# Fewer program blocks, full-row unread matmuls, and a shorter lead of the maxima over the scores

## The chip, the cores and the metric

One Trainium2 chip, all 8 cores; each core runs the same program on its own data (two cores share one of four sequences, and each writes half of its rows). The metric is the device time of the slowest core in microseconds. The engines are TensorE (PE), VectorE (DVE), ScalarE (ACT), GpSimd (POOL) and SyncE (SP, which here issues DMAs).

## The reference, cut to what matters

```python
x = x + attn_a(layernorm(x))     # 16 heads of 8, softmax(q k^T * s + phi_bias), out projection
x = x + ffn(layernorm(x))        # gates from the sequence mean mix 8 experts into W1, W2; gelu between
x = x + attn_b(layernorm(x))     # 16 heads of 64, l2-normed q and k, 2 null keys, ALiBi, causal
x = x + ffn(layernorm(x))
```

x is (4, 1024, 128) in float32. In attention a each head has rows of only 8 numbers, q and k are carried as three bf16 parts each, so a score matmul contracts 48 rows (51 with the three rows that subtract the row maximum before the exponential).

## The kernel before, in words

The program is a chain of blocks. In a block every engine has its own hand-written instruction list; engines meet by semaphores, and at a block's end they all wait for each other.

**project_a** (L72 to 280) normalizes x, makes q, k and v, splits them in three parts, stores the parts to DRAM and loads them back head by head. PE's last instruction there is the null-key matmul (L279); VectorE, ScalarE and the DMA queues work on after it.

**restart** (L2026) is a block of its own in which SP clears a stage's semaphores. It stands after project_a, after attend_a and after the first ffn.

**attend_a** (L774 to 1182) has 8 head pairs. A pair has 16 *steps*: two halves of 512 queries, each over 8 key blocks. Step g on TensorE: two scores (L1072, one per head, contraction 51 rows), two *max scores* of step u = g + LEAD (L1080, 48 rows), then the values of step g - LAG (L1136, float32, 128 rows). The two heads lie at partitions 0 and 64. ScalarE takes the exponential of each score (L979); VectorE reduces each pair of max scores to row maxima (L993); GpSimd multiplies the diagonal blocks (L927). psM (max scores) has 2 buffers and psS (scores) 3.

The row maxima of a half, 8 steps of u, go: most_of on VectorE (L1004), four small GpSimd operations (split_max, L912 to 918), a transpose on PE (turn_max, L1104), a copy on ScalarE (take_turned, L968), two DMAs of SP into three rows of q (L890), and the wait m_loaded at the first score of the half. `turn_behind` says behind which step the transpose stands:

```python
LEAD = 14
TURN = 4
def turn_behind(g):
    G, rest = divmod(g + TURN, KB)
    return G if rest == 0 and 0 < G < 2 * NPAIR else None
```

SP's list after these two DMAs is: wait m_loaded, load another pair (12 DMAs, even halves), prefetch constants. In steps 3 to 7 of a pair TensorE, ScalarE and GpSimd also take out the output of the pair before (L960, L932, turn_out L1111).

Before the first score, the lead loop does LEAD max scores; from the sixth on it adds two `keep_busy` matmuls (L1096) whose result nobody reads: 48 rows, bf16, 512 columns. More of these stand before the loop's end, in steps 1 to 3, in the last steps and at the stage's end.

**ffn** (L335 to 771) is used twice. PE (L604 on) turns the attention's output back (first use), computes gates, mixes the experts into mw1 and mw2 (`mix`, L670), then `up` (L682), gelu on ScalarE (L582) and `down` (L689). `unread` (L637) is a float32 matmul of 128 rows that nobody reads. SP loads tw1, tw2 and the weights of attention b at the start of the first ffn.

**attention b** (project_b, attend_b, out_b) follows, and then the second ffn.

Of the kernel before, what the change touches and what calls it, by code (L numbers as in the profile page):

```python
# [49 lines left out]


A_RUNS = [(5, 1), (3, 2), (0, 3)]

PROJECT_SEMS = ("x_loaded0 x_loaded1 w_loaded scaled var_ready std_ready xn_ready xn_turned xnT_copied qk_ready "
                "v_ready v_copied v_zeroed pos_loaded part1 rest_ready part2 part3q part3k step null_landed null_sq null_summed null_rooted stored0 "
# [14 lines left out]
def project_a(nc, t, d):  # L70


    with ExitStack() as c:
# [9 lines left out]
        xnT = sb("xnT", [P, L], F32)  # L83
# [4 lines left out]
        psT = ps("psT", [P, L], F32)  # L88
# [165 lines left out]
        @block.tensor  # L254
        def _(pe):
            m = nc.tensor

            def turn_xn(j):
                pe.wait_ge(s["xn_ready"], j + 1)
                for i in range(j * H, (j + 1) * H):  # L260
                    ins = m.transpose(psT[:, i * P:(i + 1) * P], xn[:, i, :], t["identf"][:])
                ins.then_inc(s["xn_turned"], 1)

            pe.wait_ge(s["w_loaded"], 32)
            turn_xn(0)
            turn_xn(1)
            pe.wait_ge(s["scaled"], 1)
            for j in range(2):
                pe.wait_ge(s["xnT_copied"], j + 1)
                for i in range(2):  # L270
                    m.matmul(psQK[i][:, cols(j)], wqkv[:, i * D:i * D + D], xnT[:, cols(j)], start=True, stop=True)\
                     .then_inc(s["qk_ready"], 1)
            for i in range(NT):
                ins = m.matmul(psV[:, i * P:(i + 1) * P], xnT[:, i * P:(i + 1) * P], wqkv[:, 2 * D:3 * D],
                               start=True, stop=True)
            ins.then_inc(s["v_ready"], 1)
            pe.wait_ge(s["null_sq"], 1)

            m.matmul(psT[:, 0:HB * NNULL], halves[:], sq[:].rearrange("p h n -> p (h n)"), start=True, stop=True)\  # L279
             .then_inc(s["null_summed"], 1)  # L280


class Steps:
# [34 lines left out]
def ffn(nc, t, d, to, name, project):  # L318
# [3 lines left out]
    with ExitStack() as c:  # L322
# [64 lines left out]
        with nc.Block() as block:  # L387
# [214 lines left out]
            def _(pe):  # L602
# [113 lines left out]
                        unread(2)  # L716
                unread(1)
                expert_gates()
                pe.wait_ge(s["mix_ready"], 1)
                mix(0, 0)  # L720
                gates()
                mix(0, 1)
                second_bias()
                if not project:
# [7 lines left out]
                if project:  # L732
                    up(1, 0)
                    up(1, 1)
                    pe.wait_ge(s["mw2_ready"], 2)
                    for i in range(H):
                        down(0, i)
                        if i % 2:
                            up(1, 2 + i // 2)
                else:  # L740
                    pe.wait_ge(s["gelu"], FB - 1)
                    unread(1)
                    pe.wait_ge(s["mw2_ready"], 2)
# [13 lines left out]
            @block.sync  # L757
            def _(sp):
                if project:
                    for n in ("tw1", "tw2"):  # L760
                        sp.dma_start(t[n][:], d[n]).then_inc(s[n + "_loaded"], 16)
                    for n in BIG:
                        sp.dma_start(t[n], d[n]).then_inc(s["also_loaded"], 16)
                    sp.wait_ge(s["also_loaded"], 16 * len(B_WEIGHTS))
                if to is not None:
                    out = to[0].rearrange("(t p) e -> p t e", p=P)
                    for j in range(2):

                        sp.wait_ge(s["x_done"], j + 1)
                        sp.dma_start(out[:, j * H // 2:(j + 1) * H // 2], piece(j)[0]).then_inc(s["stored"], 16)  # L770
                    sp.wait_ge(s["stored"], 32)


def attend_a(nc, t, d):  # L774
# [9 lines left out]
    KB = NT  # L784
    STEPS = 2 * KB
    TOTAL = NPAIR * STEPS
    LEAD = 14
    FIRST_TURN = 9
    TURN = 4
    OUT = 7  # L790
    LAG = 4
    RING = 8
    SPLIT = 9
    NULLS_AT = 7
    SPARE = 6
    SPARE_FROM = 5
    SPARE_EACH = 2

    def events(g):

# [31 lines left out]
    with ExitStack() as c:  # L832
# [217 lines left out]
        def _(pe):  # L1050
# [42 lines left out]
            def keep_busy(out, h, count=1):  # L1093

                for _ in range(count):
                    mm.matmul(out, head(q, qk_rows[h], h, 0, P), head(k, qk_rows[h], h, 0, 512), start=True, stop=True)  # L1096

            def turn_max(G):

                n = taken["turn", G]  # L1100
                pe.wait_ge(m_split, 5 * G + 5)
                if G > 0:
                    pe.wait_ge(exp_done, n - 2)
                mm.transpose(psS[n % 3][:, 0:P // 2].bitcast(BF16), mparts[:], t["identb"][:]).then_inc(s_ready, 1)  # L1104
# [34 lines left out]
                ins.then_inc(pv_done, 1)  # L1139

            pe.wait_ge(consts, 16 * A_CONSTS)
            for u in range(LEAD):
                free_for(u)
                max_score(u, 0)
                max_score(u, 1).then_inc(use_ready, 1)
                if u == FIRST_TURN:
                    turn_max(0)
                if u >= SPARE_FROM:
                    keep_busy(psS[2][:], 1, SPARE_EACH)
            keep_busy(psS[2][:], 1, SPARE)  # L1150
            last = number["out", NPAIR - 1]
            for g in range(TOTAL):
                u = g + LEAD
                for h in range(2):
                    score(g, h)
                    if u < TOTAL:
                        if h == 0:
                            free_for(u)
                        ins = max_score(u, 1 - h)
                        if h:  # L1160
                            ins.then_inc(use_ready, 1)
                    elif u >= TOTAL + 2:
                        if h == 0 and u == TOTAL + 2:
                            pe.wait_ge(use_done, last - 1)
                        keep_busy(psM[last % 2][:, (1 - h) * 512:(2 - h) * 512], 1 - h)
                if g >= LAG and (g < STEPS or g % STEPS != LAG):
                    if g >= STEPS and g % STEPS == LAG + 1:
                        values(g - LAG - 1)
                    values(g - LAG)
                elif g < LAG and g > 0:  # L1170
                    keep_busy(psO[:], 0, SPARE_EACH)
                if turn_behind(g) is not None:
                    turn_max(turn_behind(g))
                for kind, which in events(g):
                    if kind == "out":
                        turn_out(which)
            for g in range(TOTAL - LAG, TOTAL):
                values(g)
            pe.wait_ge(exp_done, len(scored))
            keep_busy(psS[0][:], 0, 4)  # L1180
            turn_out(NPAIR - 1)
            keep_busy(psS[0][:], 0, 8)

# [235 lines left out]
def project_b(nc, block, t, d, hf, last_out):  # L1421
# [19 lines left out]
    def _(sp):  # L1441
# [2 lines left out]
            sp.wait_ge(last["o_ready"], 2 * HALF)  # L1444

        if hf == 0:
            sp.dma_start(t["qb"][DB:B_M, :, :], d["b_qrows"].unsqueeze(1).broadcast_to([B_M - DB, HALF, L]))\
              .then_inc(s["rows"], 16)
        rows = d["b_krows"][hf]
# [573 lines left out]
        out.add(dve, 1)  # L2023


def restart(nc, *sems):  # L2026

    numbers = sorted(s.num for group in sems for s in group.values())

    starts = [n for n in numbers if n - 1 not in numbers]  # L2030
    ends = [n + 1 for n in numbers if n + 1 not in numbers]
    with nc.Block() as block:
        @block.sync
        def _(sp):
            for start, end in zip(starts, ends):
                sp.sem_clear(range(start, end))


def attention_b(nc, t, d):

    with ExitStack() as c:
# [41 lines left out]
def hybrid_layer(nc, d):  # L2083
    def sb(c, n, s, dt): return c.enter_context(nc.sbuf_tensor(n, s, dt))
    half = {"identh": F16, "upper": BF16, "lower": BF16}
    with ExitStack() as whole:
# [15 lines left out]
        with ExitStack() as first:  # L2102
# [3 lines left out]
            with ExitStack() as c:  # L2106
                t["sems_a"] = {n: c.enter_context(nc.semaphore("aa_" + n)) for n in A_SEMS}

                t["aa_vst"] = [x.rearrange("p (t h s e) -> p t h s e", t=NT, s=2, e=VW) for x in
                               (sb(c, "aa_vst", [P, 4096], F32)[:], big[:])]  # L2110
                t["aa_back"] = sb(c, "aa_back", [P, 512], F32)
                t["aa_pick"] = sb(c, "aa_pick", [P, 4 * VG], F32)
                t["aa_q"] = sb(c, "aa_q", [A_ODD + A_ROWS, HA // 2, L], BF16)
                t["aa_k"] = sb(c, "aa_k", [A_ODD + A_ROWS, HA // 2, L], BF16)
                t["aa_near"] = sb(c, "aa_near", [P, NT, P], F32)
                t["null_raw"] = sb(c, "null_raw", [T_M, HB, DB + 1], F32)
                t["null_split"] = sb(c, "null_split", [T_M, HB, DB + 1], F16)
                t["null_diag"] = sb(c, "null_diag", [T_M, NT], F32)
                with ExitStack() as p:
                    t["sems_p"] = {n: p.enter_context(nc.semaphore("pa_" + n)) for n in PROJECT_SEMS}  # L2120
                    project_a(nc, t, d)
                    restart(nc, t["sems_p"])
                attend_a(nc, t, d)
                restart(nc, t["sems_a"])
            with ExitStack() as c:
                t["tw1"], t["tw2"] = (sb(c, n, [P, NE, FF], F32) for n in ("tw1", "tw2"))
                ffn(nc, t, d, None, "f1", True)
            restart(nc, t["sems_f"])
        with ExitStack() as last:
            t["qa"], t["ka"] = (sb(last, "tb_" + n, [P, HALF, L], F16) for n in ("qa", "ka"))  # L2130

# [162 lines left out]
```

## Time and profile before

| | us |
|---|---|
| median of 3 runs | 601.59 |
| the three runs | 602.84, 591.78, 601.59 |
| the profiled execution's own time | 597.62 |
| its span on core 3, the slowest | 595.8 |
| spans of the 8 cores | 587.6 to 595.8 |
| PE busy on core 3 | 547.1 (92%) |
| DVE busy | 440.9 (74%) |
| ACT busy | 415.5 (70%) |

project_a lasts until about 25 us of the span, attend_a until 214.5, the first ffn until 264, attention b until 571, the second ffn to the end. All rows below are of core 3. A busy PE is not PE at full rate: the granted clock stands beside it, 1.00 being 2.4 GHz and 0.50 being 1.2 GHz. A float32 matmul has two records in the trace, and what one costs is read from the starts of consecutive ones.

### The profile page before, as it was taken

The numbers are of one execution on the slowest core, as the hardware profiler recorded it, in microseconds if no ns is written. First come the engines' busy times: TensorE is split into PE (matmuls) and PEld (weight loads), VectorE is DVE, ScalarE is ACT, GpSimd is POOL, SyncE is SP. The second block draws the span as 40 slices with busy tenths as digits, with TensorE's granted clock in tenths as the row PEclk, the third lists the DMA queues.
The fourth block names the chain that finished last, engine by engine and source line by source line (L and its number), as shares of the span: only waits on it lengthen the run. The fifth ranks groups of instructions, "written<-read, shape, count | busy, mean of one in ns | idle before, by whom it ended". The sixth has DMA issues, their size and how long they took to land. (4 is left out here: it accounts for less than half of the span.)

```text
span 595.8 us, 16580 instructions; the slowest of 8 cores (587.6 to 595.8 us)
## 1 busy us (share of the span) xinstructions
PE 547.1 (92%) x6585; PEld 348.0 (58%) x6585; DVE 440.9 (74%) x787; ACT 415.5 (70%) x821; POOL 279.5 (47%) x387
## 2 busy tenths in 40 slices
PE   4299999999999998999889999999979999999987
PEld 2133233333333345574447889998438788989864
DVE  4696999999998014259886888885997689987361
ACT  3506988998899813447664777888778298899742
POOL 5124556755674420108634555553773265666230
PEclk9655999999999989998786888888899799999999
DMA  4420201111201057013350000000245000000430
GB/s 122 141 52 23 59 21 53 54 53 43 64 3 43 3 147 277 2 32 66 93 133 21 3 3 3 3 4 7 59 100 131 20 4 4 3 4 4 152 133 18
DMA packets 30300, 32.16 MB, mean 54 GB/s; under 512 B 7309, under 2 KB 24983, under 8 KB 29599
## 3 DMA queue, kind: packets, MB, share of 16 engines
q1 hardware_dynamic: 30057, 30.91, 18.5%
q8 instruction: 53, 0.87, 0.6%
q10 hardware_dynamic: 168, 0.20, 0.1%
q14 instruction: 22, 0.18, 0.1%
HBM read 21.73 MB, written 1.84 MB: 40 GB/s over the span
## 5 line engine op out<-in xcount | busy, mean ns | idle before, releaser
L979 ACT ACTIVATE aa_prob<-aa_psS 128x512 f32<-128x512 f32 x256 | 139.0, 596 | 26.7 <-PE aa_psS L1072 23.9
L993 DVE TENSOR_REDUCE aa_mx<-aa_psM 128x2 f32<-128x1024 f32 x128 | 148.9, 1219 | 9.7 <-PE aa_psM L1080 9.1
L1837 ACT ACTIVATE tb_hi<-b_psS 128x512 f16<-128x512 f32 x144 | 87.1, 605 | 37.2 <-PE b_psS L1731 31.8
L1889 POOL TENSOR_TENSOR tb_lo<-tb_full,tb_hi 128x512 f16<-128x512 f32 x64 | 73.9, 1157 | 78.3 <-ACT tb_full L1837 77.9
L1380 DVE TENSOR_REDUCE tb_nm<-b_psM 128x1 f32<-128x512 f32 (+7 forms) x128 | 92.6, 753 | 16.0 <-PE b_psM L1357 13.7
L1730 PE MATMUL b_psS<-tb_qa,tb_ka 128*128 128x128 f16 x576 | 93.5, 230 | 1.4 <-DMA tb_qb<-tb_turned 0.4
L1731 PE MATMUL b_psS<-tb_qb,tb_kb 94*128 94x128 f16 x576 | 93.6, 231 | 0.0
L1080 PE MATMUL aa_psM<-aa_k,aa_q 48*128 48x512 bf16 x256 | 82.4, 420 | 11.6 <-DMA aa_k<-parts 9.1
L1072 PE MATMUL aa_psS<-aa_q,aa_k 51*128 51x512 bf16 x256 | 83.7, 396 | 4.3 <-ACT aa_prob L979 3.6
L1837 ACT ACTIVATE tb_full<-b_psS 128x512 f32<-128x512 f32 x144 | 87.0, 604 | 0.0
L1765 PE MATMUL b_psO<-tb_v,tb_hi 128*128 128x65 f16 x576 | 70.0, 199 | 0.9 <-POOL tb_lo L1889 0.9
L1910 DVE TENSOR_TENSOR tb_lo<-tb_full,tb_hi 128x512 f16<-128x512 f32 x80 | 56.1, 701 | 18.4 <-ACT tb_full L1837 17.0
L1767 PE MATMUL b_psO<-tb_v,tb_lo 128*128 128x65 f16 x576 | 69.7, 198 | 0.0
L1766 PE MATMUL b_psO<-tb_v,tb_hi 128*128 128x64 f16 x576 | 69.6, 197 | 0.0
L927 POOL TENSOR_TENSOR aa_prob<-aa_prob,aa_near 128x256 f32<-128x256 f32 x64 | 46.4, 730 | 41.1 <-ACT aa_prob L979 41.1
L1730 PEld LDWEIGHTS b_psS<-tb_qa,tb_ka 128*128 128x128 f16 x576 | 58.1, 103 | 3.3 <-ACT tb_full L1837 1.8
L1765 PEld LDWEIGHTS b_psO<-tb_v,tb_hi 128*128 128x128 f16 x576 | 56.9, 101 | 5.1 <-issue 1.1
L1731 PEld LDWEIGHTS b_psS<-tb_qb,tb_kb 94*128 94x128 f16 x576 | 59.5, 103 | 0.3 <-issue 0.3
L1766 PEld LDWEIGHTS b_psO<-tb_v,tb_hi 128*128 128x128 f16 x576 | 56.2, 101 | 1.1 <-issue 0.4
L1355 PE MATMUL b_psM<-tb_kc,tb_qb 91*128 91x512 f16 x192 | 55.0, 362 | 1.9 <-DVE tb_null L1315 0.8
L1767 PEld LDWEIGHTS b_psO<-tb_v,tb_lo 128*128 128x128 f16 x576 | 55.9, 100 | 0.0
L1072 PEld LDWEIGHTS aa_psS<-aa_q,aa_k 51*128 51x128 bf16 x256 | 17.4, 95 | 44.2 <-ACT aa_prob L979 37.4
(263 smaller groups left out, 1100.8 us busy)
## 6 DMA issues: line engine op xcount, KB each, us to landing
tw<-in_tw_dram SPq DMA_DIRECT2D x2, 2048.0 KB, 12.7
perm<-in_perm_dram SPq DMA_DIRECT2D x8, 256.0 KB, 3.0
tb_kb<-tb_ka SPq DMA_DIRECT2D x8, 256.0 KB, 3.8
tb_ka<-tb_ka SPq DMA_DIRECT2D x8, 256.0 KB, 3.7
tb_qa<-in_tw_dram SPq DMA_DIRECT2D x1, 2048.0 KB, 9.9
tb_ka<-in_tw_dram SPq DMA_DIRECT2D x1, 2048.0 KB, 15.0
parts<-pa_parts SPq DMA_DIRECT2D x3, 512.0 KB, 3.0
tb_qb<-tb_qa SPq DMA_DIRECT2D x6, 256.0 KB, 3.1
```

The lines of the kernel that those rows point to most:

```text
L979: nc.scalar.activation(prob[:, g % RING, h, :], psS[n % 3][:], ACT.Exp).then_inc(exp_done, 1)
L993: v.tensor_reduce(mx[:, part, :, tile], buffer_of(("max", u))[:].rearrange("p (h q) -> p h q", h=2), AX.X, ALU.max, negate=True).then_inc( ...
L1072: mm.matmul(psS[n % 3][:], head(k, rows[h], i * 2 + h, kb * P, (kb + 1) * P), head(q, rows[h], i * 2 + h, half * 512, half * 512 + 512), s ...
L1080: return mm.matmul(buffer_of(("max", u))[:, h * 512:h * 512 + 512], head(q, qk_rows[h], p * 2 + h, qb * P, (qb + 1) * P), head(k, qk_rows[ ...
L1380: ins = v.tensor_reduce(nm[:, q:q + 1], M[:, col:col + (q + 1) * P], AX.X, ALU.max, negate=True)
L1730: m.matmul(out, row("ka", P, n, *keys), row("qa", P, n, *queries), start=True, stop=False)
L1731: ins = m.matmul(out, row("kb", B_ROWS, n, *keys), row("qb", B_ROWS, n, *queries), start=False, stop=(q != kb))
L1765: m.matmul(out, hi[:, r, cols], v1, start=False, stop=False, skip_group_check=True)
L1766: m.matmul(out[:, 0:DB], hi[:, r, cols], v2, start=False, stop=False, skip_group_check=True)
L1767: ins = m.matmul(out, lo[:, r, cols], v1, start=False, stop=(q == kb), skip_group_check=True)
L1837: a.activation(to[:, r, :], psS[(par + u) % 2][:], ACT.Exp).then_inc(s["exp_done"], 1)
L1889: p.tensor_tensor(lo[:, r, :], full[:, r, :], hi[:, r, :], ALU.subtract).then_inc(s["lo_pool"], 1)
```

## The change

1. `restart` is no block of its own any more. The same semaphore clears stand at the head of SP's list in the first ffn (for project_a's and attend_a's) and in project_b (for the ffn's).
2. project_a: PE ends with 8 unread float32 matmuls of 128 rows and 512 columns.
3. attend_a: LEAD 14 to 12, TURN 4 to 3. The 48-row `keep_busy` before the last steps give way to `fill`: float32, 128 rows. Two of 512 columns before the first max score, one of 384 in each of the 12 lead steps, one of 256 in steps 1 to 3, three of 512 at the end. The bf16 ones beside the last scores stay.
4. ffn: `gates()` goes ahead of the wait for the mixer and of `mix(0, 0)`; in the first ffn the two late `up` of the second half stand behind down(0, 0) and down(0, 1), where they stood behind down(0, 1) and down(0, 3).

```diff
+A_UNREAD = 8
@@ project_a, tensor
             m.matmul(psT[:, 0:HB * NNULL], halves[:], ...).then_inc(s["null_summed"], 1)
+            for _ in range(A_UNREAD):
+                m.matmul(psT[:, 512:1024], t["identf"][:], xnT[:, 0:512], start=True, stop=True)
+def restart(sp, *sems):
...
+    for start, end in zip(starts, ends):
+        sp.sem_clear(range(start, end))
@@ ffn, tensor
                 expert_gates()
+                gates()
                 pe.wait_ge(s["mix_ready"], 1)
                 mix(0, 0)
-                gates()
                 mix(0, 1)
...
                         down(0, i)
-                        if i % 2:
-                            up(1, 2 + i // 2)
+                        if i < 2:
+                            up(1, 2 + i)
@@ ffn, sync
                 if project:
+                    restart(sp, t["sems_p"], t["sems_a"])
@@ attend_a
-    LEAD = 14
+    LEAD = 12
-    TURN = 4
+    TURN = 3
-    SPARE = 6
-    SPARE_FROM = 5
-    SPARE_EACH = 2
+    FILL = 384
...
+            def fill(out, cols, count=1):
+                for _ in range(count):
+                    mm.matmul(out[:, 0:cols], t["identf"][:], near[:].rearrange("p t e -> p (t e)")[:, 0:cols],
+                              start=True, stop=True)
...
             pe.wait_ge(consts, 16 * A_CONSTS)
+            fill(psS[2], 512, 2)
             for u in range(LEAD):
...
-                if u >= SPARE_FROM:
-                    keep_busy(psS[2][:], 1, SPARE_EACH)
-            keep_busy(psS[2][:], 1, SPARE)
+                fill(psS[2], FILL)
...
                 elif g < LAG and g > 0:
-                    keep_busy(psO[:], 0, SPARE_EACH)
+                    fill(psO, 256)
...
-            keep_busy(psS[0][:], 0, 4)
+            fill(psS[0], 512)
             turn_out(NPAIR - 1)
-            keep_busy(psS[0][:], 0, 8)
+            fill(psS[0], 512, 2)
@@ project_b, sync
         if hf == 0:
+            restart(sp, t["sems_f"])
@@ hybrid_layer
                     project_a(nc, t, d)
-                    restart(nc, t["sems_p"])
                 attend_a(nc, t, d)
-                restart(nc, t["sems_a"])
...
                 ffn(nc, t, d, None, "f1", True)
-            restart(nc, t["sems_f"])
```

## Rows read from the trace of the kernel before

**Rows 1.** The page, TensorE's granted clock in 40 equal slices, tenths
```profile
PEclk9655999999999989998786888888899799999999
```
**Rows 2.** Spans and mean granted clock of two cores
```profile
core 3: 595.8 us, clock 0.904
...
core 5: 587.6 us, clock 0.948
```
**Rows 3.** Busy time in stretches of core 3: PE, PEld, DVE, ACT, POOL, granted clock, DMA
```profile
40.00:45.00 5.00, 5.00 (x16) 1.98 (x15) 4.44 (x4) 0.00 (x0) 1.16 (x1) 0.50 0.09 24
...
60.00:100.00 40.00, 38.83 (x472) 14.34 (x468) 38.50 (x43) 35.71 (x71) 23.62 (x38) 1.00 0.16 43
```
**Rows 4.** Timeline (start, duration, engine, line): end of projection, lead, first turn and its landing
```profile
17.20 0.31 PE L279 MATMUL pa_psT<-pa_nsq,pa_halves 128*128 128x32 f32 x2
...
26.62 1.03 PE L1080 MATMUL aa_psM<-aa_k,aa_q 48*128 48x512 bf16 x4 [9.11 <-DMA aa_k<-parts]
...
27.27 9.15 DVE L993 TENSOR_REDUCE aa_mx<-aa_psM 128x2 f32<-128x1024 f32 x8 [1.16 <-PE aa_psM L1080]
...
37.83 0.29 PE L1104 MATMUL aa_psS<-identb,aa_mparts 128*128 128x128 bf16 x1
...
41.17 0.75 SPq L67 DMA_DIRECT2D aa_q<-parts  x2
```
**Rows 5.** Timeline: the first score of step 0 and of step 8
```profile
44.85 0.60 PE L1072 MATMUL aa_psS<-aa_q,aa_k 51*128 51x512 bf16 x1
...
58.15 0.39 PE L1072 MATMUL aa_psS<-aa_q,aa_k 51*128 51x512 bf16 x1
```
**Rows 6.** Timeline: float32 matmuls of 128 rows and 512 columns in project_a
```profile
10.43 1.91 PE L271 MATMUL pa_psq<-pa_xnT,pa_w 128*128 128x512 f32 x2
...
12.14 1.73 PE L271 MATMUL pa_psk<-pa_xnT,pa_w 128*128 128x512 f32 x2
...
13.70 1.02 PE L271 MATMUL pa_psq<-pa_xnT,pa_w 128*128 128x512 f32 x2
...
14.56 1.02 PE L271 MATMUL pa_psk<-pa_xnT,pa_w 128*128 128x512 f32 x2
```
**Rows 7.** Timeline: a turn ahead of an even half, SP's next issue, the scores
```profile
125.17 0.23 PE L1104 MATMUL aa_psS<-identb,aa_mparts 128*128 128x128 bf16 x1
...
127.55 0.60 PE L1080 MATMUL aa_psM<-aa_k,aa_q 48*128 48x512 bf16 x2
...
128.26 0.76 SPq L67 DMA_DIRECT2D aa_q<-parts  x2
...
128.66 0.39 PE L1072 MATMUL aa_psS<-aa_q,aa_k 51*128 51x512 bf16 x1
```
**Rows 8.** Timeline of VectorE over one pair in the middle of attend_a
```profile
116.96 2.36 DVE L993 TENSOR_REDUCE aa_mx<-aa_psM 128x2 f32<-128x1024 f32 x2 [0.32 <-PE aa_psM L1080]
119.62 0.26 DVE L1011 RECIPROCAL aa_rsum<-aa_psM 128x16 f32<-128x16 f32 x1 [0.31 <-PE aa_psM L1111]
...
122.78 9.14 DVE L993 TENSOR_REDUCE aa_mx<-aa_psM 128x2 f32<-128x1024 f32 x8
```
**Rows 9.** Timeline: first work after a plain block edge, then after one with restart
```profile
571.54 0.87 DVE L399 BATCH_NORM_STATS2 norm_stats<-x 128x6 f32<-128x128 f32 x4 [0.32 <-PEq L2044]
...
264.47 1.10 PE L1417 MATMUL b_psM<-wb_big,xqT 128*128 128x512 f32 x2 [0.72 <-PEq L2032]
```
**Rows 10.** First ffn: one microsecond of its clock (as rows 3)
```profile
216.00:217.00 1.00, 1.00 (x4) 0.35 (x3) 0.00 (x0) 0.55 (x2) 1.00 (x2) 0.50 1.17 262
```
**Rows 11.** Timeline: the first ffn's first matmuls, gates, bias, and last downs
```profile
215.10 6.07 PE L611 MATMUL f_psT<-perm,opart 128*128 128x512 f16 x20 [0.63 <-PEq L2032]
...
235.81 0.39 PE L652 MATMUL f_psG<-gw,f_hwide 128*128 128x8 f32 x2
...
237.31 0.29 PEld L659 LDWEIGHTS f_psG<-tb,f_gcol 8*128 8x128 f32 x2 [0.41 <-DVE f_gcol L444]
...
251.68 3.84 PE L689 MATMUL f_psD<-f_mw,f_u 128*128 128x128 f32 x32 [0.78 <-ACT f_u L582]
```

More of the change, by code:

```diff
@@ L280, in _ @@
              .then_inc(s["null_summed"], 1)
+            for _ in range(A_UNREAD):
+                m.matmul(psT[:, 512:1024], t["identf"][:], xnT[:, 0:512], start=True, stop=True)
+def restart(sp, *sems):
+    numbers = sorted(s.num for group in sems for s in group.values())
+    starts = [n for n in numbers if n - 1 not in numbers]
+    ends = [n + 1 for n in numbers if n + 1 not in numbers]
+    for start, end in zip(starts, ends):
+        sp.sem_clear(range(start, end))
 class Steps:
@@ L2023, in _ @@
         out.add(dve, 1)
[L2026 to L2036, printed above, removed]
 def attention_b(nc, t, d):
```

## The prediction

> **What bounds the kernel now.** I read, in this order: the page's granted clock, the spans of the cores, the table of stretches, and then the timeline of the places that the change touches. The clock line has three low digits early, a 6 and two 5s, which is 15 to 60 us, and nines after them up to 200 us [rows 1]; the table says it for shorter stretches: 0.50 in 40 to 45 us although PE was busy all of that time, 1.00 in 60 to 100 us [rows 3]. There PE is full of the 48-row bf16 `keep_busy` and does not get its clock back. So what keeps PE busy and what raises its clock are not the same thing here. In 60 to 100 us VectorE is busy 38.5 of 40 us, ScalarE 35.7, PE 38.8 [rows 3]: the first attention is bounded by VectorE's reductions (9.14 us for 8 steps, 1.14 each) with the chain PE, ScalarE, PE close behind (1.11 us a step, from 127.55 to 128.66) [rows 7, 8]. A pair lasts 20.1 us, and VectorE stands still in only 0.6 us of it, each time because PE's chain is late [rows 8]. Both are co-critical, so a new wait on PE costs nearly its full length. The cores end 8 us apart and the slower has the lower mean clock, 0.904 against 0.948 [rows 2]; that difference is older than this change and I leave it in the spread.
>
> The sum goes against the profiled execution, 597.62 us (span 595.8 and 1.8 us around it), which is 4.0 us under the median of the runs shown, 601.59. The four executions together have a mean of 598.5, and to that I apply the difference.
>
> **The projection's 8 unread matmuls.** A float32 matmul of 512 columns takes 1.71 us at half clock (starts 10.43 and 12.14) and 0.86 us at full clock (13.70 and 14.56) [rows 6]; in between the clock rose, after some five us of such full-row work. PE's last work ends at 17.5 and its next starts at 26.62 [rows 4], and the clock falls in this gap. The 8 new ones take 8 x 0.86 = 6.9 us, 17.5 to 24.4. The block ends at about 25.3 us (estimated: the first max score at 26.62 less 0.7 for the edge with restart and 0.6 for the first instructions), so they end ahead of it, and ScalarE's and the DMAs' work hides them. What is left of the gap is about 1.2 us, and I expect the clock to stay up. Without cover (they started at half clock) they would take 13.7 us and hold the block back by 6 us; the clock was up at 14.56 [rows 6], so I give this next to nothing.
>
> **Start of the lead.** The next stage begins at 25.6, 0.3 us earlier for the missing block. Two fills of 0.86 are 1.7 us, so the first max score comes at 27.3 against 26.62 now: +0.7. At full clock its pair is ready some 0.2 us sooner, so VectorE starts at 27.75 (27.27 now). A lead step has a max pair (two row groups, 0.43 us to 0.6) and a fill of 384 columns, 0.86 x 384/512 = 0.64 us: 1.07 us, under VectorE's 1.14; VectorE hides the fills, with 0.07 us to spare. At half clock that cover is gone (rivals). The first turn stands 37.83 - 27.27 = 10.56 us after VectorE's start and its rows landed by 41.17, 3.34 us later [rows 4]. In the changed kernel: 27.75 + 10.56 + 3.34 = 41.65. PE has its 12 lead steps behind it at about 40.5, so it waits 1.1 us for the landing and step 0 begins at 41.7. Now it begins at 44.85 [rows 5]. Gain 3.15 us. What is late there next is the landing of the maxima, not PE, so the shorter lead cannot bring more.
>
> **Steps 0 to 8.** Now 58.15 - 44.85 = 13.3 us, because PE is at half clock [rows 5]. At full clock: 8 x 1.11 + 0.16 for the turn + the new wait of 0.7 (next part) = 9.75. Gain 3.55, together 6.7 us.
>
> **The turn 3 steps ahead.** This is what costs. A turn of an even half stands at 125.17, SP goes on to its next issue at 128.26, so its two DMAs have landed about 3.09 us after the turn; three steps lie between turn and first score, 3.49 us to 128.66 [rows 7]. So there are 0.4 us to spare. With TURN = 3 there are two steps: 2 x 1.11 + 0.16 = 2.38 us, and the landing is 0.7 us late. PE waits in front of score(8G); its max score for VectorE, the values and thereby everything behind wait with it. VectorE has about 0.15 us of work in hand beyond what PE owes it, so 0.55 us stay. Ahead of odd halves the transposition comes one step later too, but turn_out's 1.08 us lies between, and the row has just been freed from a ScalarE queue that take_out had filled; I count these as covered, apart from the first pair, which has no turn_out (counted above). Of the even halves G = 2 is free: VectorE was a full two steps behind there. Six remain: 6 x 0.55 = 3.3 us lost. Bounds: 0 (the landing is measured by SP's next issue and can be earlier) and 6 x 1.2 = 7.2 us (GpSimd's split now ends just as the turn wants it, since the last max score comes only two steps ahead). I take 3.3. SP's other work moves along: behind an even turn it has a pair's loads (the first at 128.26) and the next turn comes 8 steps, 8.9 us, later.
>
> **The tail.** Two steps fewer of maxima lead means two fewer steps after VectorE's last reduction; this is the same gain as the earlier step 0, and isn't counted twice. The end's float32 fills (0.86 and 1.72 us) replace 4 and 8 bf16 ones of about 0.21 each: nothing. First attention: 6.7 - 3.3 = 3.4 us gained.
>
> **Block edges.** After a plain edge the first instruction stands 0.32 us behind the last of before; after one with restart 0.72 [rows 9]. The difference is 0.40, of which the clears, now in SP's list, may take back a little; I take 0.32. Two edges are left (the first is in the start above): 2 x 0.32 = 0.65 us. The clears now go ahead of SP's loads by some tenths of a us, ahead of weights that are wanted much later. Bounds 0 and 0.8.
>
> **First ffn.** It now starts at half clock (0.50 in 216 to 217 us) [rows 10]: its first matmuls (215.10) run at 0.43 us instead of 0.22 [rows 11]; eight of them, 1.6 us. Full-row fills just ahead should keep the clock up. Bounds 0 and 1.6; I take 1.6, since the same kind of matmul did it in the projection. `gates()` (two matmuls, 0.5 us) [rows 11] now goes in VectorE's wait for the mixer, and the bias matmul no longer waits 0.41 us for gcol [rows 11]: 0.4 us, here and again in the second ffn. The earlier `up`s take away the 0.78 us ahead of the last downs [rows 11], but half 0's down ends 1 us later and VectorE's chain of two norms ends the stage, so of that I keep 0.05. Both ffn: 0.85 us.
>
> Sum: 3.4 + 0.65 + 1.6 + 0.85 = 6.5 us. 597.6 - 6.5 = 591.1; from the mean of the four executions 598.5 - 6.5 = 592.0, the forecast.
>
> **Where the trace and a page differ.** In 40 to 45 us PE was busy without a gap on 48-row bf16 and the clock stayed at 0.50 [rows 3]. By the Trainium skill (TensorE: Matmul & The Clock Gate, "The HAM clock gate") sustained matmul work of any kind releases the throttle; by that sentence the kernel before would have had its full clock in the lead, the steps 0 to 8 would be at 8.9 us already and the fills would bring nothing there. The trace does not agree with it, and so the sum goes by the trace.
>
> **Rivals.**
> (A) The turn's wait is covered: landings come in time or VectorE's reserve takes them. For it: 0.4 us were to spare and 0.3 are missing. Then 3.3 and 0.7 us come back: 592 - 4 = 588. Chance 0.22.
> (B) Slower: the fills do not hold the clock up in the lead. The mechanism decides if the gap 24.4 to 25.6 plus the waits is enough to drop it and the float32 columns do not raise it again. A lead step then costs 0.43 + 1.28 = 1.71 us on PE: start 27.3 + 1.7, 12 x 1.71 = 20.5, step 0 at 49.5 instead of 41.7, and steps 0 to 8 at 13.3 instead of 9.75. That is 7.8 + 3.5 = 11.3 us over my sum: 603.3, slower than before. Against: the rise in rows 6. Chance 0.08. It beats my gain as soon as 6.5 of those 11.3 us are paid.
> (C) The denser float32 work draws the reduced clock that the slower cores show in their mean [rows 2] into the first attention. PE's 1.08 us a step at 0.81 is 1.33, over VectorE's 1.14; held for 50 steps this is 9 us: 601. Against: the clock is 1.00 in 60 to 100 us [rows 3], a stage full of float32 values already. The Trainium skill (TensorE: Matmul & The Clock Gate, "Seeing it yourself") names a limit for a die whose cores run dense matmuls. Chance 0.05.
> (D) The boundary waits cost their upper bound, 1.2 us each and 0.5 more in the first: 596.5. Chance 0.15.
> My forecast 0.50.
>
> **How the numbers follow.** Around 592 stand A at 588 and D at 596.5, and a draw of three executions moves the median by some 4 us (591.78 to 602.84 before): 584 to 600 holds eight in ten. Faster by over 2% (about what a measurement of this kernel can tell from no change) needs 12 us: only A with everything else full comes near, 0.17. Slower by over 2% needs C at length or B with more: 0.03. Within: 0.80.
>
> **What would show it.** Right: clock 1.00 from about 14 to 60 us; first max score at 27.3, step 0 near 41.7, step 8 near 51.5; a wait of PE on the DMA of aa_mT of about 0.7 us ahead of each even half and a period of 20.7 us a pair; the first ffn's first matmuls 0.22 us apart. Wrong: half clock in the lead (B), a period of 20.1 (A) or of 21.3 (D), or a 0.81 clock before 200 us (C).

## The result and the profile after

The changed kernel took 589.41 us (median of 6 runs, 584.66 to 595.98) beside 601.48 us for the kernel before on the same chip (6 runs, 591.23 to 602.84). The ratio of the two is 0.9883, 95% interval 0.9859 to 0.9907: about 6.9 us less (5.5 to 8.3 of 591.5 us), where 6.5 had been forecast. The two medians lie 12 us apart because they mix in executions in which a die ran at a lower clock (for the changed kernel 0.935 against 0.98); the ratio and everything below leave these out, and of a profile the stretches that a core spent so.

The page of the changed kernel: the header, and the granted clock in 40 slices. The 6 and the two 5s of [rows 1] are gone.

```profile
span 583.1 us, 16565 instructions; the slowest of 8 cores (577.3 to 583.1 us)
...
PEclk9999999999999999999987999998989799999999
```

The same in stretches (length; busy time and count of PE, PEld, DVE, ACT, POOL; granted clock; DMA share; GB/s), core 3. In 40 to 45 us the clock is 1.00 where [rows 3] had 0.50.

```profile
40.00:45.00 5.00, 4.64 (x24) 1.65 (x24) 4.61 (x5) 2.96 (x6) 3.04 (x3) 1.00 0.09 26
...
60.00:100.00 40.00, 37.88 (x458) 13.94 (x456) 37.78 (x42) 35.18 (x68) 23.49 (x39) 1.00 0.16 37
```

Timeline of core 3 (start, duration, engine, line, tiles, shapes, count, idle before). The unread matmuls reach to 24.2 us, the fills begin at 25.13, the first max score stands at 27.02 (26.62 in [rows 4]), the first turn at 38.24, step 0 at 41.63 (44.85 in [rows 5]).

```profile
17.04 7.11 PE L284 MATMUL pa_psT<-pa_xnT,identf 128*128 128x512 f32 x16
...
25.13 1.95 PE L1114 MATMUL aa_psS<-aa_near,identf 128*128 128x512 f32 x4 [0.98 <-PEq L75]
...
27.02 0.39 PE L1093 MATMUL aa_psM<-aa_k,aa_q 48*128 48x512 bf16 x2
...
38.24 0.23 PE L1123 MATMUL aa_psS<-identb,aa_mparts 128*128 128x128 bf16 x1 [0.35 <-POOL aa_mparts L931]
...
41.63 0.37 PE L1085 MATMUL aa_psS<-aa_q,aa_k 51*128 51x512 bf16 x1
```

Then the timeline at one even half, which answers to [rows 7]: the turn, SP's two DMAs, SP's next issue once they have landed, and the score, which waited 0.67 us for them. VectorE stands still for 0.49 us right behind it.

```profile
120.08 0.23 PE L1123 MATMUL aa_psS<-identb,aa_mparts 128*128 128x128 bf16 x1
...
120.63 1.47 SPq L903 DMA_DIRECT2D aa_q<-aa_mT  x2
...
123.16 0.76 SPq L69 DMA_DIRECT2D aa_q<-parts  x2
...
123.19 0.39 PE L1085 MATMUL aa_psS<-aa_q,aa_k 51*128 51x512 bf16 x1 [0.67 <-DMA aa_q<-aa_mT]
...
123.87 4.62 DVE L1006 TENSOR_REDUCE aa_mx<-aa_psM 128x2 f32<-128x1024 f32 x4 [0.49 <-PE aa_psM L1093]
```

The waits of PE and of VectorE in 60 to 185 us of core 3 (total us, times, longest): the landing is waited for seven times, once an even half. VectorE's row has six waits; the timeline has the seventh, 0.52 us, ending at 185.62, just behind the window. So all seven reach VectorE.

```profile
PE aa_psS L1085 <- DMA aa_q<-aa_mT: 4.8, 7, 0.7
...
DVE aa_mx L1006 <- PE aa_psM L1093: 3.2, 6, 0.6
```

VectorE's folding of a half's maxima (L1004 before, L1017 now) stands at 118.68 and 139.23 us, a pair of 20.55; before they stood 20.11 apart (122.70 and 142.81). The difference, 0.44 us, isn't VectorE's whole wait of 0.49 us there: the pair before has a wait of its own of 0.32 us at another place [rows 8], of which 0.11 are left, and the odd half's folding took 0.34 us instead of 0.17.

The timeline of the first ffn answers to [rows 9 to 11]: the edge is 0.30 us, the 20 first matmuls last 4.48 us (6.07 before), the gates (L666) stand ahead of the mixer's work, and the last downs wait for nothing.

```profile
210.48 4.48 PE L625 MATMUL f_psT<-perm,opart 128*128 128x512 f16 x20 [0.30 <-PEq L845]
...
228.14 0.39 PE L666 MATMUL f_psG<-gw,f_hwide 128*128 128x8 f32 x2
...
228.60 1.97 PE L684 MATMUL f_psD<-tw,f_mixer 128*32 128x256 f32 x32
...
231.13 1.98 PE L696 MATMUL f_psU<-f_xnT,f_mw 128*128 128x512 f32 x4
...
242.14 5.52 PE L703 MATMUL f_psD<-f_mw,f_u 128*128 128x128 f32 x48
...
256.76 1.10 PE L1435 MATMUL b_psM<-wb_big,xqT 128*128 128x512 f32 x2 [0.30 <-PEq L401]
```

**Where the time went.** A span's noise is several us, nearly all of it from attention b, which takes 296.7 to 302.7 us on the eight cores. The stages in front of it repeat far better: from one core to the next they differ by 0.1 to 0.2 us, but for the start and for core 5 of the kernel before. So I cut every trace at the same marks of PE's timeline: first max score, first score of step 0, last score, first matmul of the first ffn, its first wproj matmul, first matmul of attention b, first transpose of the second ffn, end. Step 8 of the kernel before is at 59.26 us, one step behind the row that [rows 5] and the prediction took for it (see the part on the prediction). Means over the cores, forecast beside them:

| stretch | before | after | difference | forecast |
|---|---|---|---|---|
| span's start to first max score | 26.8 | 27.5 | +0.8 (cores 1.3 apart) | +0.7 |
| to step 0 | 18.23 | 14.62 | -3.6 | -3.9 |
| step 0 to 8 (core 3) | 14.41 | 9.89 | -4.5 | -3.55 (from 13.3) |
| step 8 to the last score (core 3) | 148.5 | 152.0 | +3.5 | +3.3 |
| to the first ffn | 7.32 | 6.95 | -0.4 | -0.3 |
| to its wproj | 5.97 (core 5: 4.31) | 4.31 | -1.66 | -1.6 |
| to attention b | 43.47 | 41.97 | -1.5 | -0.8 |
| attention b | 299.6 | 299.9 | +0.3 | 0 |
| second ffn | 24.28 | 23.65 | -0.6 | -0.4 |

The sum is -7.7 us (without attention b, whose spread is greater than its difference, -8.0) beside the -6.9 of the timed runs.

### The profile page after: what moved, and what is told of

It is laid out like the page before. It is cut to its first block and busy times, and to the rows that moved or that the text cites. A ratio compares the mean times of both kernels' runs of the same rounds, so it can differ in the third digit from the quotient of the medians.

```text
span 583.1 us, 16565 instructions; the slowest of 8 cores (577.3 to 583.1 us)
## 1 busy us (share of the span) xinstructions
PE 533.6 (92%) x6595; PEld 337.9 (58%) x6595; DVE 440.8 (76%) x787; ACT 416.3 (71%) x821; POOL 281.0 (48%) x387
## 5 line engine op out<-in xcount | busy, mean ns | idle before, releaser
L1006 DVE TENSOR_REDUCE aa_mx<-aa_psM 128x2 f32<-128x1024 f32 x128 | 148.5, 1217 | 7.9 <-PE aa_psM L1093 7.0
L1750 PE MATMUL b_psS<-tb_qa,tb_ka 128*128 128x128 f16 x576 | 89.6, 222 | 2.5 <-DMA tb_qb<-tb_turned 0.6
L1751 PE MATMUL b_psS<-tb_qb,tb_kb 94*128 94x128 f16 x576 | 89.3, 222 | 0.0
L1085 PE MATMUL aa_psS<-aa_q,aa_k 51*128 51x512 bf16 x256 | 77.7, 382 | 7.4 <-DMA aa_q<-aa_mT 5.6
L1093 PE MATMUL aa_psM<-aa_k,aa_q 48*128 48x512 bf16 x256 | 75.4, 383 | 0.4
L1785 PE MATMUL b_psO<-tb_v,tb_hi 128*128 128x65 f16 x576 | 66.5, 194 | 0.9 <-POOL tb_lo L1909 0.9
L1787 PE MATMUL b_psO<-tb_v,tb_lo 128*128 128x65 f16 x576 | 66.7, 193 | 0.0
L1786 PE MATMUL b_psO<-tb_v,tb_hi 128*128 128x64 f16 x576 | 66.4, 192 | 0.0
L1785 PEld LDWEIGHTS b_psO<-tb_v,tb_hi 128*128 128x128 f16 x576 | 54.2, 98 | 4.5 <-ACT tb_full L1857 1.0
L1373 PE MATMUL b_psM<-tb_kc,tb_qb 91*128 91x512 f16 x192 | 52.4, 347 | 4.5 <-DMA tb_kc<-tb_ka 2.2
L1786 PEld LDWEIGHTS b_psO<-tb_v,tb_hi 128*128 128x128 f16 x576 | 53.0, 98 | 0.8 <-issue 0.3
L1787 PEld LDWEIGHTS b_psO<-tb_v,tb_lo 128*128 128x128 f16 x576 | 53.0, 97 | 0.0
```

The costliest lines, as they stand in the source:

```text
L1006: v.tensor_reduce(mx[:, part, :, tile], buffer_of(("max", u))[:].rearrange("p (h q) -> p h q", h=2), AX.X, ALU.max, negate=True).then_inc( ...
L1085: mm.matmul(psS[n % 3][:], head(k, rows[h], i * 2 + h, kb * P, (kb + 1) * P), head(q, rows[h], i * 2 + h, half * 512, half * 512 + 512), s ...
L1093: return mm.matmul(buffer_of(("max", u))[:, h * 512:h * 512 + 512], head(q, qk_rows[h], p * 2 + h, qb * P, (qb + 1) * P), head(k, qk_rows[ ...
L1750: m.matmul(out, row("ka", P, n, *keys), row("qa", P, n, *queries), start=True, stop=False)
L1751: ins = m.matmul(out, row("kb", B_ROWS, n, *keys), row("qb", B_ROWS, n, *queries), start=False, stop=(q != kb))
L1785: m.matmul(out, hi[:, r, cols], v1, start=False, stop=False, skip_group_check=True)
```

## The experiments

Every edit is against the changed kernel. Kernels that were not timed in rounds are compared by their stages, at the marks above.

### lead13_turn4: the turn back to 4 steps ahead

```diff
-    LEAD = 12
+    LEAD = 13
-    TURN = 3
+    TURN = 4
```

> The changed kernel with LEAD 13 and TURN 4. Theory W (the wait for the DMA of the maxima, 0.67 us ahead of every half, is what the shorter distance costs): the landing again has three steps behind the turn, the wait goes, a pair lasts 20.1 us instead of 20.57, step 0 starts at 41.6 to 41.9 since one more lead step hides behind the landing of the first maxima, and the first attention ends about 3.3 us earlier than in the changed kernel; ratio to the kernel before about 0.983. Rival V (VectorE sets the pace and the wait is only seen because PE has time): period 20.57 stays and the time is the same, 0.988. Rival P (GpSimd's split, two steps behind the last maximum, is the bound): the turn waits as long as now and the period stays above 20.4.

Step 0 came 15.58 us behind the first max score (+0.96), and from it to the last score went 158.1 us where the changed kernel needs 161.95 (-3.85): 2.9 us gained together, behind which all stages were as long as in the changed kernel. That step 0 would come no later, since one more lead step hides behind the landing, did not hold. 0.8 us of the 3.85 lie in steps 0 to 8 (9.88 to 9.07), which hold the wait ahead of the first pair's odd half (0.71 us at 51.52 in the changed kernel). The rest belongs to the even halves: from VectorE's third folding to its last it is 133.42 us in the changed kernel and 130.09 here, 3.3 us for seven waits, 0.48 each where the forecast had 0.55. The edit moves LEAD too; what that is worth can be judged by the next experiment, where a further step of it takes 0.3 us from the steps. This kernel's timed executions gave no ratio, so it was timed again (lead13_again, below). The waits of PE in 60 to 185 us (here of lead13_again, core 7): no landing is left; PE waits for GpSimd's split instead, nearly as long in sum; six of the seven are 0.7 us and stand at the turns ahead of the odd halves.

```profile
PE aa_psS L1123 <- POOL aa_mparts L931: 4.4, 7, 0.7
```

It costs nothing. By VectorE's timeline on the same core a pair lasts 20.12 us between two foldings:

```profile
117.11 0.17 DVE L1017 TENSOR_TENSOR aa_most<-aa_mx 128x8 f32<-128x8 f32 x1
...
137.23 0.17 DVE L1017 TENSOR_TENSOR aa_most<-aa_mx 128x8 f32<-128x8 f32 x1
```

The waits of VectorE in 60 to 185 us say what arrives there:

```profile
DVE aa_mx L1006 <- PE aa_psM L1093: 1.9, 6, 0.3
```

VectorE's wait is 0.3 us each time, as it is in [rows 8]; 0.7 us of PE in front of a *score* make it 0.5. LEAD 14 with TURN 4 (the next experiment) is the control: there PE doesn't wait for the split at all, but for ScalarE, some 2.5 us ahead of VectorE's wait as the 0.7 us are here; its waits in 60 to 185 us on core 0:

```profile
PE aa_psS L1085 <- ACT aa_prob L992: 3.0, 6, 0.5
```

VectorE's waits (1.9 us, six times) and the pair (20.11 us) are the same there. So a wait's length on PE is no price: it depends on where in the half it stands.

### lead14_turn4: the old lead with the fills

```diff
-    LEAD = 12
+    LEAD = 14
-    TURN = 3
+    TURN = 4
```

> The changed kernel with LEAD 14 and TURN 4 as before, so only the fills, the edges and the ffn order are left of the change. Theory W: no wait for the maxima, period 20.1, but two lead steps more of which only one hides behind the first landing: step 0 near 42.9, the first attention ends about 2.2 us earlier than in the changed kernel and 1.1 us later than with 13 and 4. Rival V: it ends 2.3 us later than in the changed kernel, as two steps of lead are then all that differs.

Step 0 came 1.17 us later than with LEAD 13 (16.74 us behind the first max score), and the steps took 157.8 us, 0.3 less. A lead longer than the turn needs costs a lead step at the start and gives a quarter of it back.

### two_queues: the second head's landing from ScalarE's queue

```diff
-                for h in range(2):
-                    row = h * A_ODD + A_M
-                    ...
-                    sp.dma_start(to, mT[h * 12:(h + 1) * 12, :]).then_inc(m_loaded, 16)
+                put_maxima(sp, G, 0)
@@ attend_a, scalar, behind the copy of the turned maxima
+                act.wait_ge(exp_done, n + 1)
+                put_maxima(nc.scalar, G, 1)
```

> The changed kernel in which SP issues the maxima of one head and ScalarE those of the other, so that the second DMA does not wait 0.73 us for the first to be issued. Theory W: the wait ahead of each half falls from 0.67 us to about 0 and the period by up to 0.4 us; ScalarE's list holds the issue (0.3 to 0.5 us, sixteen times), which takes back a part: first attention 0 to 3 us shorter. Rival V: nothing gained, 0 to 4 us lost to ScalarE.

The wait for the landing disappeared and the stage still became longer: 164.2 us for the steps, 2.3 more. Theory W's range (0 to 3 us shorter) fell, rival V's (0 to 4 us lost) held. The timeline of core 5 shows both issues of 0.73 us side by side, where SP alone needed 1.47 us for the two:

```profile
121.25 0.73 SPq L887 DMA_DIRECT2D aa_q<-aa_mT  x1
121.25 0.73 ACTq L887 DMA_DIRECT2D aa_q<-aa_mT  x1
```

ScalarE takes no exponential in those 0.73 us (it stands from 121.22 to 122.08), and PE waits for it instead (60 to 185 us of core 5):

```profile
PE aa_psS L1091 <- ACT aa_prob L998: 4.7, 12, 0.4
```

ScalarE stands in the chain of every step, SP doesn't. The landing's price is smaller than that of an issue on a co-critical engine.

### no_unread: without the projection's eight matmuls

```diff
-A_UNREAD = 8
+A_UNREAD = 0
```

> The changed kernel without the 8 unread float32 matmuls at the projection's end. Theory C (they carry the clock over the gap): PE stands still from 17.2 to 25 us, the clock is at half at the first fills, these take 1.71 us each, a lead step 1.7 us until the full-row columns have raised the clock again; if that takes some five us, as in the projection, step 0 is 3 to 5 us later than 41.6 and from there on all is as in the changed kernel. Rival F (the fills alone do it): step 0 at most 2 us later. Rival N (the clock comes back only with the values): step 0 near 49 and half clock up to step 8.

The first max score came 2.0 us later (29.6 us on the mean of the cores, 27.5 in the changed kernel) and step 0 0.5 us later still; all behind it was as long as in the changed kernel. 2.5 us lie between the two expectations (3 to 5, and at most 2). Core 3's stretches show what happened: the clock fell in the gap, the two fills of 512 columns ran at half of it, and it came back within the lead, under the fills alone.

```profile
25.00:30.00 5.00, 4.11 (x6) 1.28 (x6) 0.11 (x1) 2.08 (x3) 0.00 (x0) 0.50 0.31 72
30.00:35.00 5.00, 5.00 (x19) 1.80 (x17) 4.68 (x4) 0.00 (x0) 0.00 (x0) 0.95 0.38 89
35.00:40.00 5.00, 5.00 (x17) 1.80 (x18) 4.96 (x7) 0.00 (x0) 0.00 (x0) 1.00 0.22 37
```

So the eight matmuls are worth 2.5 us and the fills carry the rest.

### rows48 and rows48_no_unread: the old filler in the lead

```diff
-                fill(psS[2], FILL)
+                keep_busy(psS[2][:], 1, 3)
```

Three 48-row bf16 matmuls in each lead step, as much time of PE as the fill; the second kernel also has A_UNREAD = 0.

> The changed kernel with three 48-row bf16 matmuls of 512 columns in each lead step in place of the one full-row float32 fill of 384 (0.64 us of PE either way at full clock); the projection's unread matmuls and the two fills ahead of the lead stay. Theory R (columns of 48 rows do not hold the clock): it falls in the lead although PE stays busy, steps 0 to 8 take over 12 us instead of 9.5, and the last score comes 3 to 6 us later than in the changed kernel. Rival B (any busy PE holds a clock that is up): clock 1.00 all through, times as in the changed kernel within 0.3 us.

> As the run before, and also without the projection's 8 unread matmuls. Theory R: half clock from the gap until the values of the first steps, step 0 near 47, steps 0 to 8 above 12 us, 6 to 9 us lost against the changed kernel. Rival B: the lead's busy PE raises the clock by itself, as the full-row fills did without the unread matmuls (step 0 at 44.7, last score 2.5 us later than in the changed kernel).

The first of them entered the lead at full clock and lost it there at 34 us on the span of core 3. It stayed at half for more than 20 us in which PE was busy all the time:

```profile
25.00:30.00 5.00, 4.25 (x18) 1.67 (x19) 2.04 (x3) 1.94 (x3) 0.00 (x0) 1.00 0.28 71
30.00:35.00 5.00, 4.64 (x22) 1.31 (x20) 5.00 (x6) 0.00 (x0) 0.00 (x0) 0.91 0.46 101
35.00:40.00 5.00, 5.00 (x17) 1.74 (x16) 4.21 (x5) 0.27 (x1) 1.98 (x7) 0.50 0.16 28
...
50.00:55.00 5.00, 5.00 (x31) 1.45 (x30) 3.03 (x4) 3.04 (x6) 3.37 (x6) 0.50 0.00 0
```

The lead took 15.2 us (+0.6) and the steps 166.4 to 168.6 us (+5.6 on the mean), as theory R had it. In the second kernel the clock fell in the gap and was at 1.00 again behind the two fills of 512 columns (30 to 35 us of core 3), was lost again from 35 to 40 us, and the steps took 165.6 to 168.3 us. So it went on seven cores (step 0 at 43.5 to 44.7 us, as rival B had it, the steps as theory R had them); on core 0 the clock stayed at 0.50 and the lead took 19.4 us instead of 14.8 to 15.0. Entering the lead at full clock is thus not enough; what runs in it decides.

### rows128_bf16: is it the rows or the type?

```diff
-                fill(psS[2], FILL)
+                for _ in range(3):
+                    mm.matmul(psS[2][:, 0:512], t["identb"][:],
+                              t["identb"][:].unsqueeze(1).broadcast_to([P, 4, P]), ...)
```

> In each lead step the float32 fill gives way to three bf16 matmuls of 128 rows and 512 columns (the same 0.64 us of PE at full clock); all else is as in the changed kernel. The kernel with three bf16 matmuls of 48 rows there lost its clock at 33 us of the span and ended 5 us later in the stage. Theory R (the rows count: half of the array's rows idle is what lets the clock fall): clock 1.00 through 25 to 60 us, step 0 at 14.6 us behind the first max score, last score 162 us behind step 0. Theory T (the float32 type counts, its two passes or its longer stretches without a new matmul): the clock falls to 0.50 at about 33 us as with 48 rows, last score 167 to 169 us behind step 0.

The clock is 1.00 throughout (core 3), although PE is *less* busy in 35 to 40 us (4.09 us) than it was with 48 rows (5.00):

```profile
30.00:35.00 5.00, 5.00 (x25) 1.33 (x22) 5.00 (x5) 0.00 (x0) 0.00 (x0) 1.00 0.48 114
35.00:40.00 5.00, 4.09 (x21) 1.19 (x19) 4.78 (x6) 0.27 (x1) 2.56 (x7) 1.00 0.04 8
40.00:45.00 5.00, 4.41 (x26) 1.52 (x25) 4.53 (x5) 3.07 (x6) 2.93 (x3) 1.00 0.13 27
```

Step 0 stood 14.37 us behind the first max score and the steps took 162.0 us, so theory R holds and T falls: the float32 type isn't needed, 128 rows of bf16 do it. All eight cores agree (steps 0 to 8 in 9.83 to 9.89 us). The operands differ too (an identity in place of the heads' numbers); rows and data aren't told apart by this pair of kernels.

### end_48: the old filler at the stage's end

```diff
-            fill(psS[0], 512)
+            keep_busy(psS[0][:], 0, 4)
             turn_out(NPAIR - 1)
-            fill(psS[0], 512, 2)
+            keep_busy(psS[0][:], 0, 8)
```

> At the first attention's end the kernel before's twelve 48-row bf16 matmuls stand again in place of the three float32 ones. My theory (these fills are what starts the first ffn at full clock): first ffn's first matmuls at half clock, its projection begins 5.9 to 6.1 us behind its first matmul instead of 4.31, 1.6 us lost. Rival (the clock is up there anyway once the stage ends without a block of restarts between): 4.31 us stays and nothing is lost.

Neither theory holds on all cores; both outcomes came, one on each half of the chip. Cores 0 to 3 took 4.31 us to wproj, cores 4 to 7 took 5.82 to 6.00. Core 7's first ffn, at half clock from about 211 us:

```profile
210.83 6.16 PE L625 MATMUL f_psT<-perm,opart 128*128 128x512 f16 x20 [0.30 <-PEq L845]
```

In the kernel before one core of eight (core 5) kept its clock here. With the 128-row fills 8 of 8 cores keep it, in the profile of the changed kernel and in those of all the other experiments, 12 profiles in all. The slowest core sets the time, so the fills' 1.6 us count whenever the slowest isn't a lucky one. The kernel before also has the longer edge there (0.63 us against 0.30); whether that moves the odds isn't shown.

### up_late and gates_late: the two orders in the ffn, undone one at a time

```diff
-                        if i < 2:
-                            up(1, 2 + i)
+                        if i % 2:
+                            up(1, 2 + i // 2)
```

> The changed kernel with the first ffn's late up matmuls back behind down(0,1) and down(0,3). By the prediction's step the new order brings 0.05 us; the profile of the changed kernel suggests 0.7 more in this ffn than was forecast. Theory O (the order is the rest: the second half's norm chain starts with the last down, which the old order held back 0.9 us): the first ffn is 0.5 to 0.8 us longer than in the changed kernel. Rival G (the gates brought more than 0.4): it is within 0.1 us.

```diff
-                gates()
                 pe.wait_ge(s["mix_ready"], 1)
                 mix(0, 0)
+                gates()
```

> The changed kernel with gates() back behind mix(0, 0), in both ffn. Theory: 0.4 us longer in each ffn, as forecast. Rival G: 0.8 to 1.0 us in the first.

From wproj to attention b took 42.45 us with the late ups (+0.48) and 42.55 with the late gates (+0.58), each equal on all cores within 0.03; in the second ffn the late gates took 24.27 to 24.31 against 23.65 us (+0.6). Theory O is borne out at its lower end; the gates lie between the 0.4 us of their theory and the 0.8 of its rival. With the ups late the wait of PE is back, 0.78 us ahead of the last downs (core 4):

```profile
245.13 3.84 PE L703 MATMUL f_psD<-f_mw,f_u 128*128 128x128 f32 x32 [0.78 <-ACT f_u L596]
```

### changed_again and lead13_again: both on one chip, timed

> The changed kernel itself once more, for the comparison on one chip with the one below: 0.988 of the kernel before, 589 to 590 us.

> LEAD 13 and TURN 4, all else as in the changed kernel. By the stages (3.9 us fewer between first and last score, 1.0 us later start of step 0: net 2.9; spans of undisturbed cores 3 to 4 us shorter) it should take 585.5 to 586.5 us where no die is disturbed, ratio to before 0.981 to 0.984 against the changed kernel's 0.988. Rival (what it saves in the first attention is lost behind, to the clock or to a fuller second attention): the two ratios agree within 0.002.

The changed kernel had 0.9895 of the kernel before (0.9870 to 0.9919), LEAD 13 with TURN 4 had 0.9842 (0.9823 to 0.9860). The intervals don't meet: half a per cent, 3.1 us, beside the 2.9 us of the stages. The ratio is at the upper edge of what was expected, and the rival (nothing gained over the changed kernel) falls. The times in us were expected too long: 585.5 to 586.5 for LEAD 13, whose profiled execution took 582.14, and 589 to 590 for the changed kernel, whose profiled one took 584.75. It is the best version that I found, 9.3 us under the kernel before.

## Why the prediction came out as it did

- **The clock in the lead.** The mechanism was right, and it is the largest term: steps 0 to 8 took 9.89 us where 9.75 had been worked out. By the Trainium skill (TensorE: Matmul & The Clock Gate, "The HAM clock gate") the throttle follows how busy PE has been; that matmuls "of any kind" count, as the prediction puts it, was my own addition. The runs don't agree where that is read as busy time alone: 5.00 of 5 us busy on 48 rows stayed at half clock, 4.09 of 5 us with 128-row fills kept the full one.
- **Step 0.** It was forecast at 41.65 us and stood at 41.63 on core 3, which is luck: on the eight cores it stood at 41.40 to 42.75, and two misses cancel. VectorE began 0.3 us sooner than I had it (27.45), and the turn came 0.23 us later behind that. The step "PE waits 1.1 us for the landing" failed: a lead step on PE took 1.16 us where I had 1.07, so the 0.07 us to spare under VectorE's 1.14 didn't exist, and PE's last fill, at 40.59 us, was done only some 0.1 us ahead of step 0. One more lead step (LEAD 13) moved step 0 by 0.96 us, so PE bounds it there nearly as much as the landing does.
- **Steps 0 to 8: the time before was read one step short.** The prediction has 58.15 - 44.85 = 13.3 us. But the turn of that half stands behind step 4, at 54.12, and behind it come the first scores of steps 5, 6, 7 and 8; 58.15 in [rows 5] is step 7. The timeline of the kernel before, core 3:

```profile
54.12 0.29 PE L1104 MATMUL aa_psS<-identb,aa_mparts 128*128 128x128 bf16 x1
54.34 0.60 PE L1072 MATMUL aa_psS<-aa_q,aa_k 51*128 51x512 bf16 x1
...
56.32 0.60 PE L1072 MATMUL aa_psS<-aa_q,aa_k 51*128 51x512 bf16 x1
...
59.26 0.39 PE L1072 MATMUL aa_psS<-aa_q,aa_k 51*128 51x512 bf16 x1
```

  So these steps took 14.41 us before and the term should have been 4.66 us instead of 3.55; measured is 4.5. This one reading is the largest miss of the sum: with it the forecast would have been 7.6 us.
- **The unread matmuls.** Costing them at nothing was right: they end at 24.15 us, ScalarE's last copy of the block at 24.84. Without them the clock falls in the gap, comes back under the fills, and 2.5 us are lost.
- **The turn 3 steps ahead.** The landing was 0.7 us late by forecast and 0.67 to 0.71 us late in the trace. The total, 3.3 us, came out, but its two factors missed against each other: G = 2 was not free (VectorE waited 0.49 us there too, up to 62.05), so seven even halves pay instead of six, and each costs 0.48 us (lead13_turn4) instead of 0.55; a pair takes 20.55 us where 20.7 was said. Rival A (covered, pair of 20.1 us) and rival D (21.3) fell; B and C fell with the clock of 1.00 from 17 to 200 us.
- **The tail.** That its gain "is the same gain as the earlier step 0, and isn't counted twice" holds. On VectorE's own line: from step 8 (59.26 and 51.52 us) to the folding of the third half took 3.09 us before and 5.33 now (+2.24), from there to the last folding 129.94 and 133.42 (+3.5), and from that to the last score 15.49 and 13.26 (-2.23). Two steps less of lead take 2.2 us off the tail, and all of it is paid back in front; what is left is the price of the turn.
- **First ffn's start.** 1.6 us forecast, 1.66 measured, and end_48 shows the cause on four cores of eight. That it is chance without the fills was not foreseen, though core 5 of the kernel before already showed it.
- **The orders in the ffn.** Under-sized. For the gates I booked only the wait of 0.41 us that goes; but their own matmuls too leave the stretch between the mixer and the first up, which went from 3.14 us (234.81 to 237.95) to 2.53 (228.60 to 231.13). Measured 0.58, and 0.6 in the second ffn. For the ups I kept 0.05 us since the norms' chain was to end the stage; PE's last down ends 1.04 us sooner than with the late ups and 0.48 of that reach the end. Both together with the edge: 0.7 us more than forecast, and 0.2 more in the second ffn.
- **The edges.** 0.32 us each forecast. At the first ffn the wait at the edge fell from 0.63 to 0.30; the stretch around it became 0.38 us shorter, of which 0.04 are the new fills (6.99 us in end_48, 6.95 with them). At attention b it is 0.43 (1.49 less 0.58 and 0.48), as the timeline's 0.72 to 0.30 has it.
- **The sum.** Forecast 6.5, stages 7.7, timed 6.9. The misses are 1.0 us of the steps 0 to 8, read one step short, and 0.9 us of the two ffn, both in the kernel's favour, less some 0.3 us at step 0 and 0.2 at the turn. All are within the range.

## What to carry to other kernels

When a wait is added to one of two co-critical engines, its price is what arrives at the other engine, and that depends on the work left between the wait and the next hand-over: 0.7 us of PE in front of a transpose cost nothing, 0.7 us in front of a score cost 0.48 us each time. Of a synchronization one step shorter, compute lead and landing together: here one step more of each beat the version that saved the step. Cut the traces at marks and compare stretches core by core; the spans of this kernel scatter by 5 us, most of its stretches by 0.1. And count the marks by the program's order, with the turn behind its step as the fixed point: a mark one step off moved 1.1 us from one stretch of this case into the next.

## What the runs showed of the hardware that I had not expected

- With a filler of 48 rows TensorE's clock isn't merely not raised, it falls: 1.00 at 30 us, 0.50 from 34 us on, with PE busy for 4.64 and then 5.00 of 5 us.
- Whether the clock holds over the end of the first attention under 48-row fillers differs between cores that run the same program: one of eight and four of eight held it.
- The issue of a small DMA to two queues takes each of them 0.73 us, on ScalarE as on SP, and ScalarE computes nothing meanwhile.
- Attention b takes 296.7 to 302.7 us on the eight cores of one execution, for the same program (mean clock of the whole span 0.988 on the first of these cores, 0.979 on the last, 0.982 on most). That spread is greater than most of what this change did, and I have not looked for its cause.
